# A modulated layernorm's shift vector computed as one-row products on TensorE, its scale applied ahead of it

### Which function is being tuned?

```python
mod = (_silu(L0_c) @ L0_wmod).reshape(L0_c.shape[0], 6, 1, -1)   # c: 1 x 2048, wmod: 2048 x 12288
sa, ca, ga, sb, cb, gb = (mod[:, 0], ..., mod[:, 5])
h = _layernorm(x, axis=-1) * (1 + ca) + sa
x = x + ga * _L0_attn_ref(h, Wq, Wk, Wv, Wo, ...)   # q, k, v = h @ Wq.T, h @ Wk.T, h @ Wv.T, ...
h = _layernorm(x, axis=-1) * (1 + cb) + sb
x = x + gb * _L0_ffn_ref(h, w_gate, w_up, w_down)
```

### Which lines change?

The scale's 16 tiles stay on VectorE, into one accumulator. The shift's 16 tiles become, on TensorE, four products each: the column of silu(c) is the stationary operand (128 x 1), the tile is the moving one (512 columns at a time), and the 2048 sums stand in one partition of four PSUM banks. ScalarE and VectorE copy half of this row each to SBUF (`CROW`), and 16 products of one-row operands turn it onto the partitions (`mv_turn`). ScalarE multiplies the normalized x by the scale in place before the shift is known. The high part is then that plus the shift; the low part is one VectorE instruction, (x + shift) - high, where there were two. Cast and low part of the first weight tile move ahead of the shift.

```diff
-    PACC = [arena(168, 2048), arena(176, 2048)]
+    PACC = arena(168, 2048)
+    CROW = arena(176, 2048)[0:1, :]
@@ at_sp: what frees a ring slot
-                else:
-                    q.wait_ge(gemv_done, pi + 1)
+                elif pi < 16:
+                    q.wait_ge(gemv_done, pi + 1)
+                elif pi < 32:
+                    q.wait_ge(gemvp_done, pi - 15)
+                else:
+                    q.wait_ge(gemv_done, pi - 15)
@@ at_act
+        s_.wait_ge(mv_ready, 1)
+        for ci in range(16):
+            xc = X[:, ci * 1024:(ci + 1) * 1024]
+            s_.wait_ge(xn_done, ci + 1)
+            s_.activation(xc, xc, AF.Copy, scale=mvec[:, 16 + ci:17 + ci]).then_inc(xs_done, 1)
+        w_hi(0)
+        s_.wait_ge(gemvp_done, 16)
+        s_.activation(CROW[:, 0:1024], PS[0:1, 2048:3072], AF.Copy).then_inc(crow_a, 1)
         s_.wait_ge(mv_ready, 2)
         for ci in range(16):
-            s_.wait_ge(xn_done, ci + 1)
+            s_.wait_ge(xs_done, ci + 1)
             s_.activation(HHI[:, ci * 1024:(ci + 1) * 1024], X[:, ci * 1024:(ci + 1) * 1024],
-                          AF.Identity, bias=mvec[:, ci:ci + 1],
-                          scale=mvec[:, 16 + ci:17 + ci]).then_inc(hhi_done, 1)
-            if ci == 1:
-                w_hi(0)
+                          AF.Identity, bias=mvec[:, ci:ci + 1], scale=1.0).then_inc(hhi_done, 1)
@@ at_pe
         def mv_sum(v, acc):
-            t.wait_ge(gemv_done, 16 * v + 16)
+            t.wait_ge(gemv_done, 16 if v == 0 else 16 * v)
             if v >= 2:
                 t.wait_ge(mv_ready, v - 1)
+            else:
+                t.wait_ge(stat_read, 1)
+            bank = pbk[0] if v == 0 else pbk[6 + v % 2]
             for jb in range(16):
-                mm = t.matmul(pbk[6 + v % 2][:, jb:jb + 1], acc[:, jb * 128:(jb + 1) * 128],
+                mm = t.matmul(bank[:, jb:jb + 1], acc[:, jb * 128:(jb + 1) * 128],
                               ones128[:, 0:1], start=True, stop=True)
+            mm.then_inc(mvsum_done, 1)
+
+        def gemv_row(i):
+            ci = i - 16
+            ring_wait(t, "G", i)
+            w = ring_slot("G", i)
+            for nb in range(4):
+                mm = t.matmul(pbk[4 + nb][0:1, :], cfm[:, ci:ci + 1],
+                              w[:, nb * 512:(nb + 1) * 512], start=(ci == 0), stop=(ci == 15))
+            mm.then_inc(gemvp_done, 1)
+
+        def mv_turn():
+            t.wait_ge(crow_a, 1)
+            t.wait_ge(crow_v, 1)
+            for jb in range(16):
+                mm = t.matmul(pbk[1][:, jb:jb + 1], CROW[:, jb * 128:(jb + 1) * 128],
+                              ones128[0:1, 0:1], start=True, stop=True)
             mm.then_inc(mvsum_done, 1)
...
-        mv_sum(0, PACC[0])
-        mv_sum(1, PACC[1])
+        mv_sum(0, PACC)
+        t.wait_ge(silu_c, 1)
+        for i in range(16, 32):
+            gemv_row(i)
+        mv_turn()
@@ at_dve
-        for i in range(14):
-            gemv(i, PACC[0])
+        for i in range(16):
+            gemv(i, PACC)
         v.wait_ge(stat_mm, 16)
         ln_rows(0, PROWA, PROWB, PSQ[0])
-        for i in range(14, 32):
-            gemv(i, PACC[i // 16])
-            if i < 30:
-                xn(i - 14)
-        mv_final(0)
-        mv_final(1)
-        v.drain()
+        for ci in range(16):
+            xn(ci)
+            if ci == 0:
+                mv_final(0)
+        v.wait_ge(gemvp_done, 16)
+        v.tensor_copy(CROW[:, 1024:2048], PS[0:1, 3072:4096]).then_inc(crow_v, 1)
...
+        w_lo(0)
+        mv_final(1)
+        v.drain()
         for ci in range(16):
-            hb = PSQ[ci % 2]
-            v.tensor_scalar(hb, X[:, ci * 1024:(ci + 1) * 1024], mvec[:, 16 + ci:17 + ci],
-                            mvec[:, ci:ci + 1], op0=ALU.mult, op1=ALU.add)
             v.wait_ge(hhi_done, ci + 1)
-            v.drain()
-            v.tensor_tensor(HLO[:, ci * 1024:(ci + 1) * 1024], hb,
-                            HHI[:, ci * 1024:(ci + 1) * 1024],
-                            op=ALU.subtract).then_inc(hlo_done, 1)
-        w_lo(0)
+            v.scalar_tensor_tensor(HLO[:, ci * 1024:(ci + 1) * 1024],
+                                   X[:, ci * 1024:(ci + 1) * 1024], mvec[:, ci:ci + 1],
+                                   HHI[:, ci * 1024:(ci + 1) * 1024], op0=ALU.add,
+                                   op1=ALU.subtract).then_inc(hlo_done, 1)
         w_lo(1)
```

More of the change, by code:

```diff
@@ L171, in build_program @@
     gemv_done = sem("gemv_done")
+    gemvp_done = sem("gemvp_done")
+    stat_read = sem("stat_read")
+    xs_done = sem("xs_done")
+    crow_a = sem("crow_a")
+    crow_v = sem("crow_v")
     mvsum_done = sem("mvsum_done")
@@ L697, in mv_final @@
             mv = mvec[:, vec * 16:(vec + 1) * 16]
-            ps = pbk[6 + n % 2][:, 0:16]
+            ps = pbk[n if n < 2 else 6 + n % 2][:, 0:16]
             v.wait_ge(mvsum_done, n + 1)
@@ L717, in ln_rows @@
             v.tensor_scalar(tm, PS[:, 0:1024], 1.0 / DIM, None, op0=ALU.mult)
-            v.tensor_scalar(rowa, PS[:, 1024:2048], 1.0 / DIM, EPS, op0=ALU.mult, op1=ALU.add)
+            st = v.tensor_scalar(rowa, PS[:, 1024:2048], 1.0 / DIM, EPS, op0=ALU.mult,
+                                 op1=ALU.add)
+            if which == 0:
+                st.then_inc(stat_read, 1)
             v.drain()
```

### Where does the old version spend its time?

One profiled execution on the slowest core, in us unless ns is written; L12 is line 12 of the kernel. 1 busy time (PEld: TensorE's weight loads), 2 busy tenths in 40 slices (PEclk: granted clock), 3 DMA queues, 4 the chain that ended last, 5 costly groups with the idle time before them and its releaser, 6 DMA issues. The chain is left out here.

```text
span 3658.8 us, 47618 instructions; the slowest of 8 cores (3637.3 to 3658.8 us)
## 1 busy us (share of the span) xinstructions
PE 3035.0 (83%) x18938; PEld 1780.4 (49%) x18938; DVE 1788.5 (49%) x1744; ACT 1261.0 (34%) x1402; POOL 0.2 (0%) x4
## 2 busy tenths in 40 slices
PE   6179999999778876999912999999999970579899
PEld 2134444446667765444411444444444430468788
DVE  4841112221121237555567455666656666968741
ACT  2065544344353446111112444454444431101100
POOL 0000000000000000000000000000000000000000
PEclk9589999999889888999955999999999995789999
DMA  9569888888898774666541666976976937475654
GB/s 313 206 194 303 282 278 280 283 274 237 249 288 224 239 238 134 221 212 230 196 138 56 229 223 216 268 249 222 295 242 219 286 112 235 144 247 192 234 182 152
DMA packets 217706, 825.46 MB, mean 226 GB/s; under 512 B 14608, under 2 KB 104720, under 8 KB 139664
## 3 DMA queue, kind: packets, MB, share of 16 engines
q1 hardware_dynamic: 209040, 788.87, 67.7%
q10 hardware_dynamic: 8448, 33.56, 3.0%
HBM read 730.09 MB, written 92.27 MB: 225 GB/s over the span
## 5 line engine op out<-in xcount | busy, mean ns | idle before, releaser
L538 PE MATMUL PS<-AR 128*128 128x512 bf16 x4608 | 1009.6, 382 | 26.1 <-DVE AR L758 12.4
L1248 PE MATMUL PS<-AR 128*128 128x512 bf16 x4096 | 907.8, 380 | 17.8 <-DVE AR L1381 17.8
L538 PEld LDWEIGHTS PS<-AR 128*128 128x128 bf16 x4608 | 453.2, 98 | 581.5 <-issue 45.6
L1248 PEld LDWEIGHTS PS<-AR 128*128 128x128 bf16 x4096 | 401.4, 98 | 545.5 <-issue 94.0
L749 DVE TENSOR_TENSOR AR<-AR 128x2048 bf16<-128x2048 f32 x64 | 151.1, 2369 | 740.3 <-ACT AR L386 740.1
L1301 PE MATMUL PS<-AR 128*128 128x256 bf16 x4096 | 464.8, 278 | 46.5 <-DMA AR<-tD 29.6
L1301 PEld LDWEIGHTS PS<-AR 128*128 128x128 fp8e4 x4096 | 407.7, 100 | 102.6 <-issue 48.7
L391 ACT ACTIVATE AR<-AR 128x2048 f32<-128x2048 f32 x192 | 376.1, 1961 | 179.7 <-DMA AR<-wdP 122.2
L569 PE MATMUL PS<-AR 128*128 128x256 bf16 x3072 | 359.1, 282 | 38.6 <-ACT AR L410 29.1
L1160 ACT ACTIVATE AR<-AR,ppt 128x2048 int16<-128x2048 f32 x192 | 376.3, 1987 | 26.8 <-DMA AR<-wgP 25.5
L569 PEld LDWEIGHTS PS<-AR 128*128 128x128 bf16 x3072 | 310.4, 101 | 86.4 <-issue 40.8
(11 more groups left out here) (137 smaller groups left out, 1743.7 us busy)
## 6 DMA issues: line engine op xcount, KB each, us to landing
AR<-wgP SPq DMA_DIRECT2D x128, 1024.0 KB, 7.9
AR<-wuP SPq DMA_DIRECT2D x128, 1024.0 KB, 8.9
AR<-wdP SPq DMA_DIRECT2D x128, 1024.0 KB, 11.6
AR<-wmP SPq DMA_DIRECT2D x96, 1024.0 KB, 9.0
AR<-wP SPq DMA_DIRECT2D x64, 1024.0 KB, 9.7
AR<-tD SPq DMA_DIRECT2D x64, 1024.0 KB, 6.1
uscr<-AR SPq DMA_DIRECT2D x64, 512.0 KB, 13.0
AR<-uscr ACTq DMA_DIRECT2D x16, 2048.0 KB, 22.4
```

The lines of the kernel that those rows point to most:

```text
L538: mm = t.matmul(bank, wt[:, ci * 128:(ci + 1) * 128], mv[:, ci * 1024 + half * 512:ci * 1024 + half * 512 + 512], start=(k == 0), stop=(k ...
L1248: mm = t.matmul(bank[:, :], w[:, ci * 128:(ci + 1) * 128], H2Q[:, ci * 1024 + h * 512:ci * 1024 + h * 512 + 512], start=(ci == 0), stop=(c ...
```

### How fast was the old version?

| | us |
|---|---|
| three runs, median (lowest to highest) | 3674.38 (3664.5 to 3913.23) |
| the profiled execution | 3660.59 |
| its span on the slowest core (core 5) | 3658.8 |
| TensorE busy in it | 3035.0 (83%) |
| VectorE busy in it | 1788.5 (49%) |
| ScalarE busy in it | 1261.0 (34%) |

### What did the forecast say?

VectorE was taken to bound the prologue and TensorE the rest; dense products starting near 181 us instead of 215.73, 35 us earlier, a little given back to transfers, took 33 off 3666: 3633 us, range 3618 to 3690.

### Did it help?

Change in run time: -1.1%.

The changed kernel takes 3629.83 us (median of 4 runs, lowest 3624.29). Its time is 0.9887 of that of the kernel before, with a 95% interval of 0.9845 to 0.9929: a gain of 1.1% that is clear of the measurement's uncertainty and under 2%. The ratio compares the means of the comparable runs, 3669.4 us before (3664.5 and 3674.38) and 3628.0 after (3624.29, 3626.94 and 3632.72), so the gain is 41 us, with an interval of 26 to 57. The profiled execution took 3626.94 us.

The account below looks back on a forecast made before the run.

Parts of the forecast that it names:

- the rows: Prologue, TensorE: sixteen shift tiles of four one-row products, 3.4 us each, 55 us in all plus 3, ending at 152.
- the h section: End of the prologue: one VectorE instruction of 1.22 us per tile of h, 20 to 21 us against 33.5.
- the half clock: Shift products on TensorE: one-column operands don't raise the clock, 6.9 us a tile, dense start about 233, 3684 us; no own chance.
- the turn: Prologue, after the copies of the shift row: one-row products turn it, at most 7 us, shift ready near 160.
- given back to transfers: Last term of the sum: a little of the earlier dense start is lost to transfers, leaving 33 us off.
- VectorE bounds the prologue, and its start passes on one for one: Prologue: VectorE sets the dense products' start, 215.73 us before, near 181 after; the end moves about one for one.
- The size: Whole kernel: 33 us off a base of 3666, giving 3633 us; within 2% had chance 0.95.

### Why was the prediction right in its mechanism and wrong in its chances?

**The main cause.** The change starts the dense projection products earlier, 37.0 us on the mean of the eight cores (177.7 instead of 214.6; on the slowest core 39.2, 176.57 instead of 215.73), and that reaches the end: the mean span of the cores falls by 38.5 us in the profiled executions and by 35.4 over all comparable ones, and the time by 1.1% (ratio 0.9887). The larger part is the shift's sixteen tiles leaving VectorE, which was the bound of the prologue: with the rows (the shift as one-row products on TensorE) alone, and h computed as before, the dense products start at 189.0, 26.0 us earlier than on the same cores before. The smaller part is the h section, 21.0 us instead of 33.5: with that alone, and the shift still on VectorE, they start at 202.7, 12.0 us earlier. In the time, that smaller part alone doesn't show (ratio 1.0004, 0.9966 to 1.0043).

**What failed: the half clock as an open case, and the chances drawn from it.** The prediction's sum gave a gain, 33 us or 0.9%. Its range and chances were drawn so as to hold a second case as well, that products with a one-column stationary operand leave TensorE at half its clock, for 3684 us, which is slower than before. It then put both into one answer, 0.95 on "within 2%", and held "slower by over 2%" (0.03) likelier than "faster" (0.02). So its answer told a reader of no gain, and a gain clear of the uncertainty is what was measured: 41 us, 26 to 57. The step under it that failed is the clock: the rows ran at 0.65 in their first five microseconds and at 1.00 from 98.3 us on. The price of that case was about right: with every one-row product issued twice, which doubles the rows' time on TensorE, the kernel took 1.0058 of the time before. The analogy that it rested on did not carry over. In the row quoted from the kernel before, small score products (32 stationary and 32 moving columns) ran at 0.50 with TensorE busy 2.51 of 4.00 us; the one-row products (one stationary column, 512 moving ones) kept it busy 10.00 of 10.00. The Trainium skill, in TensorE: Matmul & The Clock Gate (Part 1), says that the clock is set by how busy TensorE has been recently. The trace of the rows agrees with that, but busy time alone does not tell the two cases apart: the partition sums just before the rows were busy 6.96 of 7.00 us at 0.50. Which difference between the products decides stays open.

**What was mis-sized: the turn, the rows and the transfers, all on the slow side.** From the end of the scale's sums to the shift the prediction had 58 us of rows, 1.3 of copies and at most 7 of the turn, and put the turn into the sum at its bound: shift ready near 160 us. On the slowest core these took 56.84, 1.47 and 3.98 us, and the shift was ready at 155.62. The turn is the most of it: it took 3.98 us there at a mean clock of 0.91, and from 3.70 us at 1.00 to 6.40 at 0.55 over the cores. That is most of the difference between the forecast start of the dense products, 181, and 176.57 (177.7 on the mean core). The last term is the 2 us or so "given back to transfers", for which the prediction quoted no row. No run shows it: the mean span fell by 38.5 and 35.4 us with a start 37.0 us earlier, and the scatter is larger than 2 us.

**VectorE bounds the prologue, and its start passes on one for one.** This held, to within a few microseconds. Issuing every one-row product twice moved the dense products 53.9 us later on the mean core and the mean span 56.6 us. From the start of the dense products to the end, the mean core took 3433.0 us before, 3431.4 after the change, 3434.0 with the new h section alone and 3434.2 with the products doubled. Leaving out half of the products is the exception: 3421.8 in its one execution, unexplained. That the slowest core of the changed kernel ends only 33.4 us earlier is scatter: it arises where that core's TensorE waits between values and attention, a stretch that changed by -13.8 to +12.5 us from core to core and by +2.2 on the mean.

**The rows take 55 us plus 3 at the start.** They took 56.84. The prediction priced a one-row product by the row sums of the statistics, which have 128 stationary columns. A float32 product of 512 columns shows as two passes there, of 0.43 us each at the full clock; with one stationary column a pass took 56.84 / 128 = 0.44 us, the slow start included. So the number of stationary columns did not change the price. The Trainium skill, in TensorE: Matmul & The Clock Gate (Part 2, step by step), gives the throughput of a product as one moving column per cycle. The trace agrees for the bf16 projection products: 113.60 us for 513, or 0.22 us for 512 columns, where the estimate by that page is 0.213 us at 2.4 GHz. It does not agree for a pass of float32, which took twice as long.

**The h section.** Said to be 20 to 21 us, it was 20.95 (155.62 to 176.57).

**The size.** 33 us off a base of 3666 gave 3633; the median is 3629.83, inside the range. The 33 also lies inside the measured interval of 26 to 57, so that the nearness of 3633 to 3629.83 says little about the single terms: their errors are smaller than what the times can tell apart, and only the traces show them. The range reached to 3690 only for the half clock; without that case it could have ended near 3650.

### What carries over to other kernels?

Where a prologue is bound by VectorE while TensorE stands idle, a weighted sum over partitions can go to TensorE as one-row products, at the cost of their moving columns (3.55 us for a float32 tile of 128 x 2048, where VectorE took 2.35 us) and of a turn back onto the partitions (3.7 to 7 us here). Work that needs only the first of two inputs (here the scale) belongs ahead of the second, so that the last section holds one instruction per tile on the engine that ends it. Before going further, look at the next bound: leaving out half of the one-row products moved the start by only 6.2 us on the mean core, since transfers, the order on ScalarE and the clock of the turn took over. And give a case that would turn the sign of a forecast its own chance, instead of one band that holds both.

### What did the runs show that was not expected?

- Products with a single stationary column ran at the full clock: TensorE busy 10.00 of 10.00 us, 1.00 granted. The sums over partitions just before, 32 passes with one moving column each, kept TensorE busy 6.96 of 7.00 us and ran at 0.50 throughout.
- The sixteen products of the turn took 3.70 us at a granted clock of 1.00 on one core and 6.40 us at a mean of 0.55 on another, in the same execution and after the same pause of 1.47 us; after a pause of 4.40 us, with half of the one-row products left out, they took 6.95 us at 0.50. Their price was the clock that they met, and behind the short pause it differed from core to core.
- During the rows transfers and TensorE were almost in balance: 310 GB/s with TensorE as the bound, 340 GB/s with half of the one-row products left out.
